# Attention scores of two heads in the two row halves of TensorE, in place of one head at a time with doubled queries

**Profiler page.** One profiled execution on the slowest core, in us unless ns is written; L12 is line 12 of the kernel. 1 busy time (PEld: TensorE's weight loads), 2 busy tenths in 40 slices (PEclk: granted clock), 3 DMA queues, 4 the chain that ended last, 5 costly groups with the idle time before them and its releaser, 6 DMA issues. The chain is left out here.

```text
span 4702.7 us, 83800 instructions
## 1 busy us (share of the span) xinstructions
PE 4464.1 (95%) x25752; PEld 3238.9 (69%) x25752; DVE 3535.1 (75%) x5152; ACT 3037.9 (65%) x5235; POOL 1190.4 (25%) x1442
## 2 busy tenths in 40 slices
PE   7999997899999999999999999999999999999787
PEld 6787875677777777777777777777777777777332
DVE  2202012888888888888888888888888888888699
ACT  2101011777777777777777777777777777777687
POOL 5444441111111112121111111111111222111443
PEclk9999998999999999999999999999999999999898
DMA  4322223223322322332233222332232233222797
GB/s 138 85 67 76 75 76 94 95 92 101 99 90 94 103 92 90 98 103 92 90 94 103 92 90 93 100 99 90 94 103 92 90 96 105 92 90 72 262 348 261
DMA packets 278094, 507.57 MB, mean 108 GB/s; under 512 B 43408, under 2 KB 92560, under 8 KB 277904
## 3 DMA queue, kind: packets, MB, share of 16 engines
q1 hardware_dynamic: 225616, 480.62, 31.4%
q10 hardware_dynamic: 52288, 25.18, 2.2%
HBM read 346.30 MB, written 92.28 MB: 93 GB/s over the span
## 5 line engine op out<-in xcount | busy, mean ns | idle before, releaser
L686 ACT ACTIVATE pt_hi<-t_ps 128x512 f16<-128x512 f32 x2048 | 1111.9, 595 | 731.2 <-PE t_ps L594 641.9
L781 DVE TENSOR_REDUCE neg_max<-s_ps 128x1 f32<-128x1024 f32 x1024 | 1251.8, 1222 | 355.1 <-PE s_ps L582 336.1
L766 DVE SCALAR_TENSOR_TENSOR pt_lo<-t_ps,pt_hi 128x512 f16<-128x512 f32 x2048 | 1304.8, 678 | 39.9 <-ACT pt_hi L686 35.7
L698 ACT ACTIVATE probs<-s_ps,shift 128x1024 f32<-128x1024 f32 x1024 | 1142.5, 1116 | 126.4 <-DVE shift L785 57.0
L594 PE MATMUL t_ps<-ident,probs 128*128 128x128 f32 x8192 | 1081.9, 275 | 69.3 <-ACT probs L698 66.2
L594 PEld LDWEIGHTS t_ps<-ident,probs 128*128 128x128 f32 x8192 | 929.1, 141 | 280.9 <-DVE pt_lo L766 125.7
L855 POOL TENSOR_TENSOR inv_wide<-inv,ones 128x128 f32<-128x128 f32 x512 | 194.0, 400 | 2289.3 <-DVE inv L803 1241.1
L582 PE MATMUL s_ps<-k_sb,q_x 128*128 128x512 f32 x2048 | 695.9, 421 | 4.5 <-DMA q_y<-q_x 4.5
L582 PE MATMUL s_ps<-k_sb,q_y 128*128 128x512 f32 x2048 | 646.9, 397 | 0.0
L610 PE MATMUL pv_ps<-pt_hi,v_sb 128*64 128x512 f16 x4096 | 624.8, 385 | 0.0
L315 DVE TENSOR_TENSOR k_lo<-t_ps,k_hi 128x512 fp32r<-128x512 f32 x32 | 22.1, 692 | 628.1 <-ACT k_hi L271 628.1
(11 more groups left out here) (94 smaller groups left out, 6071.9 us busy)
## 6 DMA issues: line engine op xcount, KB each, us to landing
k_sb<-k_scr SPq DMA_DIRECT2D x256, 512.0 KB, 3.9
v_sb<-v_scr SPq DMA_DIRECT2D x128, 512.0 KB, 3.4
x_in<-x SPq DMA_DIRECT2D x63, 1024.0 KB, 7.8
x_in<-x SPq DMA_DIRECT2D x128, 256.0 KB, 3.4
q_x<-q_y SPq DMA_DIRECT2D x256, 128.0 KB, 2.2
q_y<-q_x SPq DMA_DIRECT2D x256, 128.0 KB, 2.3
p_scr<-proj SPq DMA_DIRECT2D x128, 256.0 KB, 2.0
p_in<-p_scr SPq DMA_DIRECT2D x32, 1024.0 KB, 7.3
```

The lines of the kernel that those rows point to most:

```text
L686: nc.scalar.mul(pt_hi[:, p % 2, k // NT, half * (MT // 2):(half + 1) * (MT // 2), (k % NT) * P:(k % NT + 1) * P], t_ps[half].rearrange("p ...
L698: nc.scalar.activation(probs[:, k % 2, :], s_ps[k % 2][:, :], ACT.Exp, bias=shift[:, k % 2:k % 2 + 1], accum_out=sums[:, p % 2, k % NT, k ...
L766: nc.vector.scalar_tensor_tensor(out=pt_lo[at], in0=t_ps[half].rearrange("p (t n) -> p t n", n=P), scalar=P_SCALE, in1=pt_hi[at], op0=ALU. ...
L781: nc.vector.tensor_reduce(neg_max[:, b], s_ps[k % 2][:, :], AX.X, ALU.max, negate=True).then_inc(max_done, 1)
```

**Starting point.**

- time, median of 3: 4701.77 us (4697.52 to 4706.41)
- span of the profiled execution: 4702.7 us
- PE busy: 4464.1 us (95%)
- PE weight loads busy: 3238.9 us (69%)
- DVE busy: 3535.1 us (75%)
- ACT busy: 3037.9 us (65%)
- POOL busy: 1190.4 us (25%)
- DMA moved: 507.57 MB, 108 GB/s

**Task.**

```python
Q = _conv(x, Wq, 1)
K = _conv(x, Wk, r)
V = _conv(x, Wv, r)
Qh = Q.reshape(b, NH, DK, n).transpose(0, 1, 3, 2)
Kh = K.reshape(b, NH, DK, nr).transpose(0, 1, 3, 2)
Vh = V.reshape(b, NH, DK, nr).transpose(0, 1, 3, 2)
attn = jnp.einsum('bhnd,bhmd->bhnm', Qh, Kh) * scale + bias
attn = jax.nn.softmax(attn, axis=-1)
out = jnp.einsum('bhnm,bhmd->bhnd', attn, Vh)
p = _conv(out, Wproj, 1)
# then batch norm of p, y = x + p, and a norm of y over the channels
```

**Change tried.** The scores of two heads are made in one go for the same 128 queries: head 0 in rows 0 to 63 and head 1 in rows 64 to 127 of TensorE, each with three products of 64 rows (high with high, high with low, low with high) in place of two products of 128 rows. Each goes to a score tile of its own. The scores are issued every second unit, for units k and k+1, the even units being head 0 and the odd ones head 1. The maxima of both come right after each other on VectorE, the transposes and splits are those of two units back, in place of one, and probabilities and shifts are held in four buffers in place of two. The query parts are stored once, as 128 partitions of a high and a low part, with one split per pair on each engine; the DMA doubling is gone, and the keys are stored and loaded with one transfer per part or pair in place of two.

```diff
@@ -400,13 +397,13 @@
-        q_x = sb("q_x", [P, 2, 2, CH], F32R)
-        q_y = sb("q_y", [P, 2, 2, CH], F32R)
-        probs = sb("probs", [P, 2, NR])
+        q_hi = sb("q_hi", [P, 2, CH], F32R)
+        q_lo = sb("q_lo", [P, 2, CH], F32R)
+        probs = sb("probs", [P, 4, NR])
         pt_hi = sb("pt_hi", [P, 2, 2, MT, CH], F16)
         pt_lo = sb("pt_lo", [P, 2, 2, MT, CH], F16)
-        neg_max = sb("neg_max", [P, 2])
-        shift = sb("shift", [P, 2])
+        neg_max = sb("neg_max", [P, 4])
+        shift = sb("shift", [P, 4])
         ones = sb("ones2", [P, P])
...
@@ -483,26 +479,14 @@
         def k_load(sp, c, p):
             wait(sp, scores_ready, PU * (CP * c + p - 1))
             sp.sem_inc(loads, 1)
-            for hh in range(2):
-                sp.dma_start(k_sb[:, p % 2, hh, :].bitcast(F32),
-                             k_scr[c // NCH, 2 * p + hh].rearrange("s d m -> (s d) m")
-                             ).then_inc(k_landed[p % 2], 16)
+            sp.dma_start(k_sb[:, p % 2, :, :].bitcast(F32), k_scr[c // NCH, p].rearrange("s p m -> p s m")
+                         ).then_inc(k_landed[p % 2], 16)
         def v_load(sp, c, p):
             wait(sp, pv_sum, CP * c + p - 1)
             sp.sem_inc(loads, 1)
             sp.dma_start(v_sb[:, p % 2], v_scr[c // NCH, p]).then_inc(v_landed[p % 2], 16)
             sp.dma_start(f_sb[:, p, :], f_scr[c // NCH]).then_inc(v_landed[p % 2], 16)
-
-        def q_double(sp, pair, par):
-
-            for hh in range(2):
-                own, other = slice(hh * DK, (hh + 1) * DK), slice((1 - hh) * DK, (2 - hh) * DK)
-                sp.wait_ge(q_lo_done, 2 * pair + hh + 1)
-                sp.dma_start(q_x[other, par, hh, :].bitcast(F32), q_y[own, par, hh, :].bitcast(F32)
-                             ).then_inc(q_doubled[par][hh], 16)
-                sp.dma_start(q_y[other, par, hh, :].bitcast(F32), q_x[own, par, hh, :].bitcast(F32)
-                             ).then_inc(q_doubled[par][hh], 16)
...
@@ -569,21 +550,24 @@
                         mm.then_inc(q_sum, 1)
                 def scores(c, p, k):
-                    unit, hh, nt = PU * (CP * c + p) + k, k // NT, k % NT
+
+
+                    unit, nt = PU * (CP * c + p) + k, k // 2
                     if k == 0:
-                        pe.wait_ge(k_landed[p % 2], 32 * (CP // 2 * c + p // 2) + 32)
-                    if nt == 0:
-
-                        pe.wait_ge(q_doubled[p % 2][hh], 32 * (CP // 2 * c + p // 2) + 32)
-                    wait(pe, exp_done, unit - 1)
-                    ps = s_ps[k % 2]
-                    for n, q in enumerate((q_x, q_y)):
-                        for m in range(NR // CH):
-                            mm = nc.tensor.matmul(ps[:, m * CH:(m + 1) * CH],
-                                                  q[:, p % 2, hh, nt * P:(nt + 1) * P],
-                                                  k_sb[:, p % 2, hh, m * CH:(m + 1) * CH],
-                                                  start=(n == 0), stop=(n == 1))
-                    mm.then_inc(scores_ready, 1)
+                        pe.wait_ge(k_landed[p % 2], 16 * (CP // 2 * c + p // 2) + 16)
+                        pe.wait_ge(q_lo_done, CP * c + p + 1)
+                    wait(pe, exp_done, unit)
+                    terms = ((q_hi, 0), (q_hi, 1), (q_lo, 0))
+                    for m in range(NR // CH):
+                        for n, (q, part) in enumerate(terms):
+                            for hh in range(2):
+                                own = slice(hh * DK, (hh + 1) * DK)
+                                mm = nc.tensor.matmul(s_ps[hh][:, m * CH:(m + 1) * CH],
+                                                      q[own, p % 2, nt * P:(nt + 1) * P],
+                                                      k_sb[own, p % 2, part, m * CH:(m + 1) * CH],
+                                                      start=(n == 0), stop=(n == 2))
+                                if m == NR // CH - 1 and n == 2:
+                                    mm.then_inc(scores_ready, 1)
                 def turn(unit, k):
...
@@ -592,7 +576,7 @@
                         for i in range(MT // 2):
                             m = half * (MT // 2) + i
                             mm = nc.tensor.transpose(t_ps[half][:, i * P:(i + 1) * P],
-                                                     probs[:, k % 2, m * P:(m + 1) * P], ident[:, :])
+                                                     probs[:, k % 4, m * P:(m + 1) * P], ident[:, :])
                         mm.then_inc(turned, 1)
...
@@ -629,10 +613,10 @@
                         cc, mo = tile_at(c, p)
                         for k in range(PU):
                             unit = PU * pair + k
-                            if there(unit, UNITS):
+                            if k % 2 == 0 and there(unit, UNITS):
                                 scores(c, p, k)
-                            if there(unit - 1, UNITS):
-                                turn(unit - 1, (k - 1) % PU)
+                            if there(unit - 2, UNITS):
+                                turn(unit - 2, (k - 2) % PU)
                             if k < 2 and there(cc * CT + mo, TILES):
                                 if k == 0 and there(pair - 2, PAIRS):
...
@@ -668,12 +652,10 @@
             @block.scalar
             def _(act):
-                def q_split(pair, par, hh):
-                    if hh == 0:
-                        act.wait_ge(q_sum, pair + 1)
-                        wait(act, scores_ready, PU * (pair - 1))
-                    own = slice(hh * DK, (hh + 1) * DK)
-                    nc.scalar.mul(q_x[own, par, hh, :], g_ps[own, :], SCALE).then_inc(q_hi_done, 1)
+                def q_split(pair, par):
+                    act.wait_ge(q_sum, pair + 1)
+                    wait(act, scores_ready, PU * (pair - 1))
+                    nc.scalar.mul(q_hi[:, par, :], g_ps[:, :], SCALE).then_inc(q_hi_done, 1)
                 def pt_split(c, p, k):
...
@@ -694,10 +676,10 @@
                     if k == 0:
                         wait(act, inv_done, pair - 1)
                     act.wait_ge(shift_done, unit + 1)
-                    wait(act, turned, 2 * unit - 2)
-                    nc.scalar.activation(probs[:, k % 2, :], s_ps[k % 2][:, :], ACT.Exp,
-                                         bias=shift[:, k % 2:k % 2 + 1],
-                                         accum_out=sums[:, p % 2, k % NT, k // NT:k // NT + 1]
+                    wait(act, turned, 2 * unit - 6)
+                    nc.scalar.activation(probs[:, k % 4, :], s_ps[k % 2][:, :], ACT.Exp,
+                                         bias=shift[:, k % 4:k % 4 + 1],
+                                         accum_out=sums[:, p % 2, k // 2, k % 2:k % 2 + 1]
                                          ).then_inc(exp_done, 1)
...
@@ -713,11 +695,13 @@
                                 wait(act, stats_done, n)
                                 wait(act, proj_stored, 16 * n)
                                 nc.scalar.copy(proj[:, :], g_ps[:, :]).then_inc(proj_done, 1)
-                            if k in (4, 5) and there(pair + 1, PAIRS):
-                                q_split(pair + 1, (p + 1) % 2, k - 4)
-                            if there(unit - 1, UNITS):
-                                pt_split(*((c, p, k - 1) if k else (*pair_at(c, p, 1), PU - 1)))
-                            if there(unit, UNITS):
+                            if k == 4 and there(pair + 1, PAIRS):
+                                q_split(pair + 1, (p + 1) % 2)
+                            if k % 2 and there(unit, UNITS):
+                                exps(c, p, k)
+                            if there(unit - 2, UNITS):
+                                pt_split(*((c, p, k - 2) if k >= 2 else (*pair_at(c, p, 1), PU - 2 + k)))
+                            if k % 2 == 0 and there(unit, UNITS):
                                 exps(c, p, k)
                             if k == 2 and there(pair - 2, PAIRS):
                                 act.wait_ge(o_done, pair - 1)
...
@@ -750,19 +733,30 @@
             @block.vector
             def _(dve):
-                def q_split(pair, par, hh):
-                    own = slice(hh * DK, (hh + 1) * DK)
-                    dve.wait_ge(q_hi_done, 2 * pair + hh + 1)
-                    nc.vector.scalar_tensor_tensor(out=q_y[own, par, hh, :], in0=g_ps[own, :], scalar=SCALE,
-                                                   in1=q_x[own, par, hh, :], op0=ALU.mult,
+                def q_split(pair, par):
+                    dve.wait_ge(q_hi_done, pair + 1)
+                    nc.vector.scalar_tensor_tensor(out=q_lo[:, par, :], in0=g_ps[:, :], scalar=SCALE,
+                                                   in1=q_hi[:, par, :], op0=ALU.mult,
                                                    op1=ALU.subtract).then_inc(q_lo_done, 1)
+
+                def highest(c, p, k):
```

(68 more changed lines are left out.)

**Forecast.** It took a chain between TensorE and VectorE as the bound: 7.95 us plus some 0.25 is 8.2 us per two units against 6.91, so 1.29 us x 512 = 660 us more: 5360 us, range 5200 to 5600, slower 0.93.

**After the run.** Slower: a run takes 17.7% more time than it did.

The changed kernel takes 5532.98 us (median of four runs, 5527.85 to 5542.24) against 4703.4 us in the runs beside it: 1.1767 times the time before, 95% interval 1.175 to 1.1783, or 830 us more. The profiled execution has a span of 5526.1 us.

A forecast was written before the change was run, and what follows sets the result against it.

The forecast's parts named there:

- The sum of the chain: Attention stage, two units: scores, maxima with shifts, low halves, last transposes and products in turn, together 7.95 us.
- 1.61 us from scores to first maximum: Start of the cycle: scores take TensorE 1.41 us, then 0.2 us until VectorE starts the first maximum.
- 3.14 for the two maxima: VectorE: two maxima with their shifts, 2 x 1.57 us by the start of what follows one.
- 1.79 for split and last transposes: VectorE's two low halves at 1.29 us, then TensorE's last four transposes at 0.5 us.
- 1.41 for the block: TensorE: the other products behind the transposes and ahead of the next scores, 1.41 us.
- the extras: Per two units: queries' split, half of an output scaling, switches between tile shapes; some 0.25 us on average, by estimate.
- The gain expected of the products: TensorE's scores: two of eight product slots go from two units, some 0.5 us less per two units.
- The outcome that was given 0.05: TensorE's own work stays the bound, maxima and splits in its shadow: 235 us saved, 4465 us; faster 0.05.
- row halves run one after the other: Score products of the two row halves not together: another 1.4 us per two units, near 6080 us.

**Why the prediction was right.**

**The forecast** was 5360 us (5200 to 5600), slower with a chance of 0.93, and the kernel took 5532.98 us against 4703.4. It expected that the new order makes one chain of scores, two maxima, a split, transposes and a block of products, 8.2 us for two units of work in place of 6.91. Direction and mechanism held, and the forecast increase was 660 us where 830 were measured.

**Main cause.** The cost is the order that came with the row halves, and not the row halves. The scores of two heads are made at once and their maxima taken back to back, so that VectorE gets to the low split (the rest of the transposed probabilities behind their float16 half) of the unit two back only after the second maximum; TensorE's transposes of the next unit write the same banks and wait for that split; and in TensorE's program order a block of products stands behind them and ahead of the next scores. With that block moved ahead of the waiting transposes, and nothing else changed, the kernel took 4774 us: 759 of the 830 us are gone. With the split put between the two maxima it took 5109 us, 424 us less than the changed kernel. With the order kept and the twelve products of 64 rows replaced by eight of 128 rows (which sum over both heads, so the scores are other numbers) it took 5537 us, as long as the changed kernel.

**The sum of the chain** was given as 1.61 us from scores to first maximum, 3.14 for the two maxima, 1.79 for split and last transposes, 1.41 for the block: 7.95 us, and 8.2 with the extras. A cycle of two units in which TensorE ran at full clock showed 1.79, 2.89, 1.74 and 1.57: 7.99 us. Two terms were 0.18 and 0.16 us too small, one was 0.25 and one 0.05 too large; that the sum comes out to 0.04 us is luck. A pair of heads has four such cycles, told apart by the other products in them: output projection, queries, and twice the value products. At full clock they average 32.81 / 4 = 8.20 us. This part gives (32.81 - 27.65) x 128 = 660 us, the forecast figure.

**The term that was missing** is TensorE's clock. The sum took every product at the rate of the kernel before, whose stage was granted 1.00. In the changed kernel TensorE waits 1.7 to 1.8 us for the low split in the cycles of the output projection and in the first of the two value cycles, and in 41 and 31 of 88 of them the products behind the wait ran at half the rate (a granted clock of 0.59 in the 4 us behind one such wait). In the other two, where the wait was 1.35 us or less, no cycle was slow. The slow cycles, with what they delay behind them, cost 1.32 us a pair, 169 us in all.

That waiting causes it was tried by filling these waits with products made twice. With row halves no slow cycle came behind a filled wait any more; 16 slow ones were left, all behind the stops of 1.95 and 1.17 us on average at which the longer loop was fetched anew, once in four pairs. In spite of these stops the kernel took 5509 us, 24 us less. With products of 128 rows, where 38 of 88 value cycles had been slow, none was slow after the filling and the stage was granted 1.00. The time did not fall there, 5537 us both ways, since the fetch cost 0.76 us a pair where the falls had cost 0.78.

The Trainium skill (TensorE: Matmul & The Clock Gate, Part 1) says that the default state of the clock is throttled and that activity releases it; by that rule a kernel with waits pays twice, and the filled waits agree. The stops of 2.28 us on average in that last kernel, with no slow cycle behind them, show that the length of one wait does not settle it.

The term could have been seen in the kernel before. There TensorE waited once in four pairs for the exponentials, 27 times from 1200 to 4200 us, 1.5 to 2.1 us each; behind three of these waits its products ran at the lower clock, as here:

```profile
2144.72 1.70 PE L594 MATMUL t_ps<-ident,probs 128*128 128x128 f32 x8 [1.87 <-ACT probs L698]
...
2146.66 0.63 PE L556 MATMUL g_ps<-o_hi,wp_lo 128*128 x1
2147.08 0.63 PE L556 MATMUL g_ps<-o_lo,wp_hi 128*128 x1
```

The new order turned one such wait in four pairs into two in every pair.

**The gain expected of the products** was two slots of eight, 0.46 to 0.5 us for two units. The mechanism held: twelve products of 64 rows took 1.60 us in pairs of halves, eight of 128 rows in the same order 1.86 us. The size did not: the chain had 1.41 us for the twelve, and the gain was 0.26 us in the scores and 0.14 us for two units (0.55 us a pair) in the whole cycle. Less counts in the cycle because the first head's tile is complete before the last product: the first maximum began 1.70 to 1.79 us after the start of the scores with row halves and 1.83 to 2.02 us with 128 rows. In the row halves the first two pairs of products took 0.57 us where the next two took 0.46, and there is another 0.1 us at the end of the scores. The Trainium skill (TensorEngine Tiling (Array Packing), Key Properties) has it that tiles work independently and that a change of tiling mode drains TensorE; the trace agrees with the first, and these tenths fit the second. So do the 128-row scores in the same order: 1.87 us behind other products of 128 rows and 128 columns, 1.97 us behind the value products, which use half the columns. By such tenths the 1.04 us of scores that the forecast read before the change are four slots of 0.23 us and a switch. No run changes the switches alone.

**The outcome that was given 0.05**, a faster kernel in which maxima and splits finish in the shadow of TensorE's work and 235 us are saved, did not come even with the block of products moved ahead of the waiting transposes: there a pair takes 28.06 us against 27.65 before, and TensorE still waits 0.3 to 0.8 us for the low split in two cycles of four. **That row halves run one after the other**, near 6080 us, is ruled out by the 1.60 us for twelve products.

What stays open: why the lower clock came in about half of the cycles with the same wait and not in all, and whether products of 64 rows by themselves bring it down sooner. With products of 128 rows it came in 3 of 87 output-projection cycles in place of 41 of 88. The wait was 1.65 us in 65 of these 87, and none of them was slow; where it was 1.73 us as in the changed kernel, 3 of 22 were. At the loop's stops 16 of 22 were slow with row halves and none of 22 with 128 rows, but the second stop was shorter there (0.50 us against 1.17). In the value cycles it was 38 of 88 with 128 rows against 31 of 88 with row halves, though the wait was shorter, 1.74 us against 1.82. These do not point one way.

**What to carry to other kernels.**

When a change pairs up work that was one at a time, write down the loop through the engines' program orders, who waits for what that stands behind what, before counting the instructions saved: here a saving of 0.14 us for two units came with a chain 1.3 us longer. Put independent work ahead of an instruction that waits, not behind it; that alone was worth 759 us. And where a forecast makes TensorE wait, add a term for the lower clock behind a long wait, from a row at either level: here 1.2 to 1.5 us each time it fell, in about four of ten waits of 1.7 to 1.8 us.

**What the runs showed of the hardware.**

- The clock fell within a stage in which TensorE is 84% busy, behind single waits of 1.7 to 1.8 us; in the case shown the granted clock was 0.59 in the 4 us behind the wait and 0.99 in the next 4. Slow cycles were on average 1.2 to 1.5 us longer than plain ones (9.72 us against 8.39, 9.98 against 8.53, and with products of 128 rows 9.87 against 8.66).
- Products of 64 rows in the two row halves, each half writing a score tile of its own, ran together: twelve in 1.60 us, where eight of 128 rows took 1.87 us, and 1.97 us behind products of half the columns.
- A loop a little longer cost a stop at each turn. With 27800 products in the program the loop ran without one (28 instruction packets on the queue); with 28056 and with 30104 there were 280 and 282 packets and, at each turn of four pairs, a stop of 2.0 to 2.3 us on average and mostly a second, of 0.5 to 1.2 us on average. Where between 27800 and 28056 the limit lies, no run tells. Work put into an idle slot has this price too.
